# The first expert layer routed in one pass, and in three parts of 5, 9 and 18 groups

### What is the reference?

```python
def ffn(x):                                   # x: (16384, 256), already normalized
    logits = x @ router_w + router_b          # 8 experts
    w, idx = top_k(logits, k=2); w = softmax(w)
    gate, up = x @ we_gate[idx], x @ we_up[idx]       # for each of the two experts
    return sum_k w[k] * ((silu(gate) * up) @ we_down[idx[k]])

x = x + 0.5 * ffn(layernorm(x))               # first expert layer  (m1)
x = x + attention(layernorm(x))               # attention           (at)
x = x + 0.5 * ffn(layernorm(x))               # second expert layer (m2)
```

### Which lines change?

A new class `First` replaces `Moe` for `m1`. The 32 groups are cut into three parts of 5, 9 and 18 groups, each with its own regions of the sorted buffer and its own table, and the expert blocks of a part stand in the program beside the routing of the next part. One list of steps, `plan`, ordered by a due time in units, is walked by all engines; a unit is a quarter of a block once blocks run, and a group begins every 12, 14 or 16 units. The parts have 47, 79 and 151 blocks, 277 in all. While groups are being routed, `xturn`, `hturn` and `down` have one bank each in place of two; the others serve the routing. The gathered rows and the blocks' buffers get memory of their own beside the groups'. The weights' splitting is spread over the first groups. The logits are computed with the router's weights (padded to 32 columns) as the stationary operand, four token tiles into four strips of 32 rows, and turned back by one transpose. ScalarE normalizes in place of VectorE, and GpSimd takes the power -1/2 in place of ScalarE's root and VectorE's reciprocal.

```diff
+class First(Moe):
+    XB, XT, Z, NX, NYB = 8, 2, 4, 8, 6
+    KINDS = ("stats0", "stats1", "moments", "power", "newton", "normal0", "normal1", "turn0", "turn1", "logits", "lturn", "top", "index",
+             "pick", "rank", "ranks", "place", "scatter0", "scatter1", "scatter2", "scatter3")
+    PACES = {12: (0, 1, 2, 3, 6, 7, 7, 9, 10, 12, 14, 16, 17, 18, 19, 21, 22, 22.5, 25, 28, 31),
+             14: (0, 2, 3, 4, 10, 11, 12, 14, 15, 17, 19, 21, 23, 26, 27, 29, 33, 34, 37.5, 41, 44.5),
+             16: (0, 2, 3, 4, 10, 11, 12, 14, 15, 17, 19, 22, 24, 28, 29, 31, 37, 38, 42, 46, 50)}
...
+        self.cuts = (0, *cuts, NG)
+        self.NH = NH = len(self.cuts) - 1
+        self.CB = 4 * max(b - a for a, b in zip(self.cuts, self.cuts[1:])) + 1
+        self.CAP = 128 * self.CB
+        self.NR = NR = NH * E
+        self.stops = [8 * c + (E - 1) * (p + 1) for p, c in enumerate(self.cuts[1:])]
+        self.NB = NB = self.stops[-1]
...
+    def order(self):
+        cuts = self.cuts
+        due, start, last = [], 0, {}
+        for g in range(self.NG):
+            period = 12 if g < cuts[1] else 14 if g < cuts[2] else 16
+            for kind, at in zip(self.KINDS, self.PACES[period]):
+                due.append((start + at, kind, g))
+                if kind == "place":
+                    last[g] = start + at
+            due.append((start - 30 if g >= self.XB else -1, "load", g))
+            start += period
+        for i in range(24):
+            due.append((0 if i < 3 else 5 + 2.6 * (i - 3), "share_in", i))
+            due.append((5.5 + 2.6 * i, "share", i))
+        for p, c in enumerate(cuts[1:]):
+            for piece in range(4):
+                due.append((last[c - 1] + 1 + 2 * piece, "table", p, piece))
+            due.append((last[c - 1] + 1.6, "pads", p))
+        end = last[self.NG - 1] + 14
+        due += [(end, "rows"), (end + 6, "gates"), (end + 80, "tables")]
+        due.sort(key=lambda item: item[0])
+        began = last[cuts[1] - 1] + 7.5
+        def until(t):
+            while due and due[0][0] <= t:
+                yield due.pop(0)[1:]
+        yield from until(began)
+        yield from (("xload", j) for j in range(self.NX))
+        yield from (("xturn", 0), ("xturn", 1))
+        t, part, self.twin = began, 0, None
+        for j in range(self.NB + 2):
+            done = not any(item[1] in self.KINDS or item[1] == "table" for item in due)
+            if done and self.twin is None and j % 2 == 0:
+                self.twin = j + 2
+            for item in (("gu", j) if j < self.NB else None, ("hturn", j - 1) if 1 <= j < self.NB + 1 else None,
+                         ("xturn", j + 2) if j + 2 < self.NB else None, ("down", j - 2) if j >= 2 else None):
+                if item:
+                    yield item
+                if item and item[0] == "gu":
+                    if j >= 2:
+                        yield ("ystore", j - 2)
+                    if j + self.NX < self.NB:
+                        yield ("xload", j + self.NX)
+                t += 1
+                yield from until(t)
+        yield from (("ystore", self.NB - 2), ("ystore", self.NB - 1))
+        assert not due and self.twin
+    def bank_of(self, j):
+        return 1 if j >= self.twin and j % 2 else 0
+    def before_turn(self, j):
+        return j if j <= self.twin else j - 1
+    def tensor(self, e, w, bank):
...
+            if kind in ("turn0", "turn1"):
+                g, k = at[0], int(kind[4])
+                w.wait_ge(*self.normed.at(g + 1))
+                w.wait_ge(*self.xT_full.at(2 * g + k))
+                w.wait_ge(*self.tabled.at(tables))
+                for t in range(4):
+                    ins = e.transpose(bank[1][:, 128 * t:128 * t + 128], self.X[:, g % self.XB, t, 128 * k:128 * k + 128], self.ident[:])
+                ins.then_inc(self.x_turned.sem, 1)
+            if kind == "logits":
+                g = at[0]
+                w.wait_ge(*self.xT_full.at(2 * g + 2))
+                w.wait_ge(*self.lg_taken.at(g))
+                for k in range(2):
+                    for t in range(4):
+                        ins = e.matmul(lgb[32 * t:32 * t + 32, 0:128], self.rwt[:, k, :], self.xT[:, g % XT, k, 128 * t:128 * t + 128],
+                                       start=(k == 0), stop=(k == 1))
+                ins.then_inc(self.logits.sem, 1)
+            if kind == "lturn":
+                g = at[0]
+                w.wait_ge(*self.lT_full.at(g + 1))
+                e.transpose(lgb[:, 128:256], self.lT[:], self.ident[:]).then_inc(self.l_turned.sem, 1)
...
+            if kind == "down":
+                i = at[0]
+                if i == self.twin:
+                    w.wait_ge(*self.rk_taken.at(NG))
+                w.wait_ge(*self.h_split.at(i + 1))
+                w.wait_ge(*self.y_taken.at(self.before_turn(i)))
+                for k in range(2):
+                    for p, n in ((0, 2 * D), (1, D)):
+                        ins = e.matmul(bank[6 + self.bank_of(i)][:, 0:n], self.hT[:, i % 2, p, 128 * k:128 * k + 128],
+                                       self.wdn[:, k, bass.ds(expert[i] * 2 * D, n)], start=(k == 0 and p == 0), stop=(k == 1 and p == 1))
+                ins.then_inc(self.y_done.sem, 1)
+    def scalar(self, e, w, bank):
...
+            if kind in ("normal0", "normal1"):
+                g, half = at[0], int(kind[6])
+                w.wait_ge(*self.spread.at(g + 1))
+                for t in (2 * half, 2 * half + 1):
+                    ins = e.activation(self.X[:, g % self.XB, t, :], self.X[:, g % self.XB, t, :], ACT.Identity,
+                                       bias=self.nm[:, g % Z, t:t + 1], scale=self.rs[:, g % Z, t:t + 1])
+                if half:
+                    ins.then_inc(self.normed.sem, 1)
...
+    def vector(self, e, w, bank, own):
...
+            if kind == "newton":
+                g = at[0]
+                z = g % Z
+                sq, rs, ve = self.sq[:, z, :], self.rs[:, z, :], self.ve[:, z, :]
+                w.wait_ge(*self.root.at(g + 1))
+                k = own.end(e.tensor_tensor(sq, rs, rs, ALU.mult))
+                w.wait_ge(*k)
+                k = own.end(e.scalar_tensor_tensor(sq, sq, -0.5, ve, ALU.mult, ALU.mult))
+                w.wait_ge(*k)
+                k = own.end(e.scalar_tensor_tensor(rs, sq, 1.5, rs, ALU.add, ALU.mult))
+                w.wait_ge(*k)
+                e.scalar_tensor_tensor(self.nm[:, z, :], self.mv[:, z, :, 0], -1.0, rs, ALU.mult, ALU.mult).then_inc(self.spread.sem, 1)
...
+    def gpsimd(self, e, w, own):
...
+            if kind == "power":
+                g = at[0]
+                w.wait_ge(*self.var.at(g + 1))
+                e.tensor_tensor(self.rs[:, g % self.Z, :], self.ve[:, g % self.Z, :], self.half[:], ALU.pow).then_inc(self.root.sem, 1)
+            if kind in ("scatter0", "scatter1", "scatter2", "scatter3"):
+                g, t = at[0], int(kind[7])
+                xb = g % self.XB
+                w.wait_ge(*self.normed.at(g + 1))
+                w.wait_ge(*self.placed.at(g + 1))
+                for k in range(2):
+                    e.indirect_dma_start(self.xs, bass.IndirectOffsetOnAxis(ap=self.idx[:, xb, t, k:k + 1], axis=0),
+                                         self.X[:, xb, t, :], None).then_inc(self.scattered[xb].sem, 16)
...
-        m1 = Moe(nc, sig, NT, flat(x), None, xs, ys, cst, we, [], "m1", tables)
-        att = Attention(nc, sig, x, ys[0:128 * 264, :], tables, x1, x2, parts, mdram, xs, routes, cst, wa, sig.ends())
+        m1 = First(nc, sig, NT, flat(x), xs, ys, cst, we, tables, (5, 14))
+        att = Attention(nc, sig, x, ys[0:128 * m1.NB, :], tables, x1, x2, parts, mdram, xs, routes, cst, wa, sig.ends())
```

More of the change, by code:

```diff
@@ L199, in __init__, with expert_shares @@
             self.added = sig.new("m_added", NG)
-        self.shares = []
+        self.shares = self.expert_shares()
+    def expert_shares(self):
+        out, w = [], self.wt
         for x in range(E):
             for h in range(2):
-                self.shares.append((w["gu"[h]][x], [t[:].rearrange("p k (e h n) -> p k e h n", e=E, h=2)[:, :, x, h, :] for t in self.wgu]))
-            self.shares.append((w["d"][x], [self.wdn[:].rearrange("p k (e q n) -> p k e q n", e=E, q=2)[:, :, x, q, :] for q in range(2)]))
+                out.append((w["gu"[h]][x], [t[:].rearrange("p k (e h n) -> p k e h n", e=E, h=2)[:, :, x, h, :] for t in self.wgu]))
+            out.append((w["d"][x], [self.wdn[:].rearrange("p k (e q n) -> p k e q n", e=E, q=2)[:, :, x, q, :] for q in range(2)]))
+        return out
     def route_memory(self, sb):
```

388 lines of the change are left out of this document (added).

### What does the profiler show before the change?

One profiled execution on the slowest core, in us unless ns is written; L12 is line 12 of the kernel. 1 busy time (PEld: TensorE's weight loads), 2 busy tenths in 40 slices (PEclk: granted clock), 3 DMA queues, 4 the chain that ended last, 5 costly groups with the idle time before them and its releaser, 6 DMA issues.

```text
span 5793.6 us, 112565 instructions
## 1 busy us (share of the span) xinstructions
PE 5294.2 (91%) x34816; PEld 3144.4 (54%) x34816; DVE 4624.7 (80%) x14390; ACT 3392.3 (59%) x7117; POOL 2829.0 (49%) x2873
## 2 busy tenths in 40 slices
PE   5559999388999999999999999999999999699997
PEld 5548888234444444444444444444444444488885
DVE  7735555477899899898998989989989898556786
ACT  1125555246676666766767667666676766455553
POOL 6740000244647657566475664765756424300555
PEclk9999999689999999999999999999999999899998
DMA  5533333444555555555455554555555443333787
GB/s 174 174 110 105 105 105 105 132 97 94 133 106 123 122 111 128 111 117 127 102 131 109 127 136 105 126 115 112 128 111 118 108 93 77 125 106 111 243 256 234
DMA packets 538663, 731.84 MB, mean 126 GB/s; under 512 B 80312, under 2 KB 454368, under 8 KB 538080
## 3 DMA queue, kind: packets, MB, share of 16 engines
q1 hardware_dynamic: 488928, 590.35, 42.1%
q0 software_dynamic: 49152, 134.28, 7.6%
HBM read 426.83 MB, written 297.53 MB: 125 GB/s over the span
## 4 chain that ended last, share of the span: by engine, by line
PE 72%; POOL 11%; DVE 10%; issue 4%; DMA 1%; SPq 1%; ACT 1%; POOLq 0%; DVEq 0%; ACTq 0%
PE psum L1362 14%; PE psum L1199 13%; PE psum L397 13%; PE psum L1208 10%; PE psum L415 6%; POOL xs L667 4%; DVE at_mx L1510 4%; PE psum L1212 3%; POOL at_xT L1672 2%; PE psum L386 2%; PE psum L405 2%; PE psum L1257 2%; PE psum L1338 2%; POOL at_Sd L1751 1%; DVE at_Sd L1505 1%
## 5 line engine op out<-in xcount | busy, mean ns | idle before, releaser
L1428 ACT ACTIVATE at_P<-psum 128x512 f32<-128x512 f32 x4096 | 2126.1, 603 | 997.0 <-PE psum L1208 530.5
L1510 DVE TENSOR_REDUCE at_mx<-psum 128x4 f32<-128x512 f32 x3584 | 2218.0, 680 | 182.2 <-PE psum L1199 175.3
L1199 PE MATMUL psum<-at_kst,at_qst 96*128 96x128 bf16 (+3 forms) x7168 | 1596.7, 293 | 73.8 <-DVE at_mx L1510 50.6
L1208 PE MATMUL psum<-at_qst,at_kst 99*128 99x512 bf16 (+3 forms) x5120 | 1461.4, 318 | 42.6 <-ACT at_P L1428 42.5
L1199 PEld LDWEIGHTS psum<-at_kst,at_qst 96*128 96x128 bf16 x7168 | 615.3, 98 | 1350.2 <-DVE at_mx L1510 580.6
L1362 PE MATMUL psum<-at_P,at_V 128*17 128x512 f32 x8192 | 1101.6, 610 | 0.0
L1751 POOL TENSOR_TENSOR at_Sd<-at_Sd,at_m 128x1024 f32<-128x1024 f32 x256 | 484.4, 1898 | 820.8 <-DVE at_m L1519 817.7
L1208 PEld LDWEIGHTS psum<-at_qst,at_kst 99*128 99x128 bf16 x5120 | 490.4, 98 | 179.4 <-ACT at_P L1428 67.0
L1212 PE MATMUL psum<-at_ident,at_Sd 128*128 128x128 f32 x2048 | 564.0, 275 | 0.0
L1505 DVE CUSTOM_DVE_ANT_0 at_Sd<-psum,at_Dm 128x128 f32<-128x128 f32 x2048 | 442.3, 286 | 60.4 <-PE psum L1199 59.9
L708 POOL DMA_INDIRECT m2Y<-ys,m2yi x256 | 244.4, 955 | 488.4 <-DVE m2X L631 414.1
(11 more groups left out here) (274 smaller groups left out, 8129.2 us busy)
## 6 DMA issues: line engine op xcount, KB each, us to landing
parts<-at_pt SPq DMA_DIRECT2D x768, 128.0 KB
at_qst<-parts SPq DMA_DIRECT2D x768, 128.0 KB
at_kst<-parts SPq DMA_DIRECT2D x128, 384.0 KB
m2X<-xs SPq DMA_DIRECT2D x288, 128.0 KB
ys<-m2X SPq DMA_DIRECT2D x288, 128.0 KB
m1X<-xs SPq DMA_DIRECT2D x264, 128.0 KB
ys<-m1X SPq DMA_DIRECT2D x264, 128.0 KB
at_kst<-parts SPq DMA_DIRECT2D x128, 256.0 KB
```

What stands on the lines that cost most here:

```text
L1199: ins = e.matmul(bank[z % 4][:, col - 512 * u:col - 512 * u + ln], self.qst[0:96, s, side, 128 * t:128 * t + 128], self.kst[0:96, s, 1 - s ...
L1208: ins = e.matmul(turns[a % 3][:, q0 - 512 * qh:q0 - 512 * qh + ln], self.kst[0:99, s, side, 128 * kb:128 * kb + 128], self.qst[0:99, s, 1 ...
L1428: e.activation(self.P[:, i % NP, 512 * qh:512 * qh + 512], turns[a % 3], ACT.Exp).then_inc(self.taken.sem, 1)
L1510: e.tensor_reduce(self.mx[:, p % 2, hh, 8 * o + 4 * u:8 * o + 4 * u + 4], of, op=ALU.max, axis=AX.X).then_inc(self.s_read.sem, 1)
```

### What were the times without the change?

| what | us |
|---|---|
| time, median of 3 runs | 5794.91 (5790.86 to 5797.52) |
| span of the profiled execution | 5793.6 |
| TensorE busy in that span | 5294.2 (91%) |
| VectorE busy | 4624.7 (80%) |
| ScalarE busy | 3392.3 (59%) |
| GpSimd busy | 2829.0 (49%) |

### Faster or slower?

Run time went down by 0.8%.

| | before | after |
|---|---|---|
| time, median us | 5795.69 (5790.86 to 5797.52) | 5750.11 (5744.37 to 5753.41) |
| ratio, with 95% interval | | 0.992 (0.9907 to 0.9933) |
| span of the profiled execution, us | 5793.6 | 5749.0 |
| gate and up matmuls of m1's first block, from us | 360.1 | 108.8 |
| last matmuls of m1 end, us | 1034.6 | 989.4 |

The account below looks back on a forecast made before the run. TensorE was taken to set m1's pace from the first block on: 90 + 703 + 108 + 45 = 946 us, 89 us earlier than before. With attention and m2 unchanged, that gave 5706 us, range 5660 to 5755.

Parts of the forecast that it names:

- the first block at 90 us: Start of m1's blocks: five groups at 10 us, loads, the weights' splitting and one table come before it.
- 277 blocks at 2.54 us: m1's blocks on TensorE: 703 us in all, 33 us of it for the 13 new blocks.
- 4 us of routing matmuls: TensorE's transposes, logit and ranking matmuls for each group beside the blocks: 108 us for 27 groups.
- 1.7 us of waits: Allowance for each group routed beside m1's blocks, for VectorE's program order and single banks: 45 us in all.
- the single banks: Three steps of a block have one bank instead of two beside the routing; part of the 45 us of waits.
- VectorE being over 80% full: Beside the routing, VectorE has 4 x 1.5 us for blocks plus 5.7 us for a group, in 14 us.
- the clock at full speed: m1's blocks beside the routing were put at 2.54 us each, with no term for a lower clock.
- bound by no engine: m1's routing before the change: VectorE busy 72 of 100 us, TensorE 63, and 10.2 us a group.
- The logits' matmuls: Eight for each group on TensorE in m1's routing, taken at 0.19 us each like the transposes.
- The way to slower: 108 blocks beside routing take 4.1 us each, losing 168 us, not 45; about 5829 us; chance of slower 0.06.

### Why the prediction came out at half its gain

The prediction put `m1`'s end at 946 us, 89 us earlier than before, from four terms: the first block at 90 us, 277 blocks at 2.54 us, 4 us of routing matmuls for each of the 27 groups beside the blocks, and 1.7 us of waits for each. The direction was right and the range of 5660 to 5755 us held the time, but the gain was 45.6 us, not 89.

**The main cause of the gain** is that blocks run on TensorE beside the routing. With the same new routing and no cuts, so that all blocks stand behind all routing, the kernel took 5841.9 us; with the cuts it took 5750.1. The overlap is worth 92 us, after paying for the 14 more blocks that the parts need, and the new routing alone gains nothing: without the overlap it leaves the kernel 46 us slower than before. GpSimd is then full at 11.1 us a group, where it had been full at 10.2, and the first scatter comes 13 us later than before.

**Why it is not more: the waits, and the clock behind them.** The prediction allowed 45 us for waits and put them on the single banks and on VectorE being over 80% full. That step failed in its mechanism. Measured were 72.5 us, and 63.3 of them on one step: the ranking matmuls, which stand a quarter of a block behind the pick (VectorE's choice of the two experts) in the program; waits for the single banks were 0.3 us. The pick stands on VectorE behind a product that waits for `silu`, and `silu` on ScalarE behind half a normalization of 1.09 us, which waits for VectorE in its turn: in the wait looked at, 1.26 of 2.56 us went by between the end of gate and up and the start of `silu`. VectorE was busy for 62 to 66 us of 100 there, so it was not full; the steps only stood too close to each other in the order. Moving the ranking later took 25.6 us off, and uncovered the same wait between normalization and turning, 47.5 us. With both moved by about a block the kernel gained 92.2 us on the kernel before, 46.6 us more than the change. Only then did the single banks, the prediction's reason, show, with some 24 us of waits.

The prediction held the clock at full speed, and that failed too. Beside the routing the granted clock was 0.91 to 0.93: mostly 2.4 GHz, and 1.2 GHz in stretches behind waits. With idle transposes put into the ranking's wait, and nothing else changed, it was 0.97 to 1.00, and the kernel took 16 us less; with the two waits moved away and no idle work it was 0.97 to 1.00 as well. This fits what the Trainium skill says in "TensorE: Matmul & The Clock Gate" (Part 1, "What's actually happening"): the throttled state is the default, and activity releases it.

**The first block came at 109 us, not 90.** The prediction allowed 10 us for each of the five groups and 40 us for loads, the weights' splitting and a table, and read the routing before as bound by no engine. That reading failed: the row it took the scatters' number from had 152.9 us of scatters on GpSimd and 47.8 us of issue between them in 200 us, which makes GpSimd full, so that the power moved to it adds its time. From 40 to 105 us after the change the five groups' 40 scatters take 40.5 us, their issue 10.4 us, and the powers that moved to GpSimd 5.6 us:

```profile
...
L1235 POOL DMA_INDIRECT xs<-m1X,m1idx x40 | 40.5, 1012 | 23.7 <-DVE m1idx L1155 13.2 <-issue 10.4
L1228 POOL TENSOR_TENSOR m1rs<-m1ve,m1half 128x4 f32<-128x4 f32 x5 | 5.6, 1124 | 0.2
```

The first scatter starts at 39.4 us and the last ends at 101.2, so the five groups took 61.8 us, not 50; 5.1 us of it GpSimd waited for VectorE's indices between groups. The last scatter lands at 103 us, and the gathering of the first blocks waits for that. The other 7 us lie outside the groups, where the start alone came 13 us later than before; one program order costs time there as well. The first group's normalization stands behind the first piece of the weights' splitting, ScalarE waits for that piece's load until 18.4 us, and the first normalization starts at 20.4 us. In the kernel before it started at 10.8 us, on VectorE, and the first scatter at 26.5.

**Terms that were too high.** The logits' matmuls fill 15.5 us for 24 groups, 0.65 us a group, where 1.5 us had been put in. The Trainium skill's "TensorEngine Tiling (Array Packing)", section "When to Use Tiling", says that a stationary operand with 32 free columns allows four column tiles. The trace agrees that they overlap: the 16 records of a group, 279 ns each, fill 0.64 us together, while four transposes of the same 128 columns fill 0.60 us. Before, with 8 moving columns, the logits filled 3.6 us a group (75.2 us for 336 records), but in a stretch in which TensorE looks to have been at its lower level; the new ones took 1.08 us in such a stretch, at 26 us. A block alone took 2.50 us, not 2.54; without cuts the same class took 2.54, and why was not tried.

The sum again, with what was measured:

| term, us | predicted | measured |
|---|---|---|
| first block | 90 | 109 |
| 277 blocks | 703 | 693 |
| waits of TensorE beside the routing | 45 | 72 |
| lower clock (by the idle transposes) | 0 | 16 |
| routing matmuls, and the rest | 108 | 99 |
| end of `m1` | 946 | 989 |

The last term is what is left over: 27 groups at 3.7 us, in which the blocks' own matmuls are also longer by some 4% beside the routing at a clock of 0.97 to 1.00 (409 ns for 392). The clock's 16 us is what the idle transposes gave back; they filled only part of the waits.

That the time fell within the range was luck in part: three terms were too low, by 62 us together, and two too high, by 19 us. With those two at their predicted sizes the time would have been about 5769 us, above the range.

**The way to slower** was that each of the 108 blocks beside the routing would wait on its single banks and take 4.1 us. It did not come about: those waits were 0.3 us, and from 150 to 550 us there were 95 blocks in 400 us, 4.2 us each with the groups' own matmuls, the waits and the lower clock in it, where 4.1 us and the predicted 4 us a group would have made 5.1.

### What carries over to other kernels?

When work is put beside other work in one program order, a step on the bounding engine must stand further behind the step it needs than the longest chain in front of that one on the other engines, and taking away one such wait may only uncover the next: list all of them before moving one. Ask for an engine's issue time as well as its busy time before calling it free, since that decides whether cheaper steps elsewhere can gain anything. And waits on TensorE that come back with every group can cost a second time through its clock: here 27 waits, 63.3 us in all, came with a granted clock of 0.91 to 0.93, and 16 us of that came back when they were partly filled with idle work.

### What did the runs show of the hardware?

A granted clock of 1.00 early in a trace has to be checked against durations. The first block's gate and up matmuls come at a recorded 1.00 and take 2.92 us; a block's six take 1.54 to 1.66 us later at the same reading (204 to 222 us):

```profile
...
106.00 0.69 PE L977 MATMUL psum<-m1ident,m1xg 128*128 128x128 f32 x2 [10.49 <-DMA m1xg<-xs]
...
108.81 2.92 PE L988 MATMUL psum<-m1wgu,m1xgT 128*128 x6 [0.43 <-issue]
...
```

In the kernel before it was the same: 2.92 us at 360.1, and the routing's transposes took 425 ns at a recorded 1.00 against 273 ns in the blocks. Six such matmuls that ran mostly in a stretch recorded at 0.50 (from 228.4 us after the change) took 2.57 us. By these durations TensorE looks to have been at its lower level early in the trace, whatever the row says.
